# A decoder layer on one Trainium2 core: the product with the value weights, from the whole 128x128 block to its two diagonal 64x64 blocks

## The chip, the core and the metric

The kernel runs on one core of a Trainium2 chip. The metric is the device time of one execution in microseconds (us). Before the change the median of three runs is 2440.58 us (2440.55 to 2442.27).

## The reference, cut to what matters

For each of 16 sequences (256 tokens, 2048 features) the reference computes a causal sigmoid attention, a linear cross attention with 8 heads of 64 channels, and a routed low-rank feed-forward, each followed by a layer norm. The change touches the cross attention. There `k` and `v` are the same tensor `ctx`, and per head (cut from the reference):

```
kh = einsum('bcn,oc->bon', k, Wk) -> 8 heads of 64;  softmax over the 2048 positions
vh = einsum('bcn,oc->bon', v, Wv) -> 8 heads of 64
context = einsum('bhdn,bhen->bhde', kh, vh)          # 64 x 64 for each head
out = einsum('bhde,bhdn->bhen', context, softmax(qh) * SCALE)
out = einsum('bcn,oc->bon', out.reshape(b, 512, -1), Wo) + bo
```

A context of one head multiplies the keys of that head with the values of that head only.

## The kernel before, in words

The kernel never builds the values. For each pair of heads (index `h` 0 to 3, 128 of the 512 channels) it forms G = softmaxed keys times `ctx` transposed (128 x 256), and then multiplies G with the value weights. So one 128x128 product per pair holds the two wanted 64x64 contexts on its diagonal and two unwanted ones beside it.

The code is raw: each engine has its own list of instructions, written out by hand in one function per engine, and semaphores tie the lists together. A loop `rounds` runs over the sequences; in each round `heads(i)` does the attention and the keys, `linear(i)` the queries and the output. PSUM has eight banks; `bank_full[b]` counts filled uses, `bank_free[b]` emptied ones, and `full`, `freed`, `free` turn a stage's name into a wait.

The chain that the change touches runs once per pair and round, 64 times in all:

- `g_scale` (L827, ScalarE) brings G from PSUM into `gs`.
- `mt(i, h, 0)` (L480, TensorE): two 128x128 transposes of `gs` into PSUM.
- `gt_copy` (L832, ScalarE): the result into `gt` (128 x 2 x 128).
- `mt(i, h, 1)` (L483, TensorE): two accumulating fp32 matmuls, `wv` columns of the pair as the stationary operand, `gt` as the moving one, result 128x128.
- `cx_mask` (L1331, VectorE): the result times `pairmask`, which is 1 on the two diagonal blocks and 0 beside them, into `cx`.
- `mt(i, h, 2)` (L486, TensorE): `cx` times the output weights `wo`, 128x256.
- `m_add` (L1337), `m_hi_part` (L837), `m_lo_part` (L1342): bias, then a split into two parts for later matmuls.

Where these steps stand in TensorE's list differs with the pair. For `h` = 0 and 1 the three `mt` steps stand between the column chunks of the key projection of the next pair (`kproj`, through `three`, L403 to L405: three matmuls for one product). For `h` = 2, `mt(i, 2, 1)` stands between two parts of `context` of pair 3, after the transposes L447, and before `q_product(i, 1)`. For `h` = 3 they stand at the start of `linear`: `mt` 0, a query product, `mt` 1, the four transposes of L595, `mt` 2. On VectorE `cx_mask(i, 0)` stands after `probs`, `xd_make` and `key_min(i, 1, 0)`; `cx_mask(i, 3)` stands first in `linear`, ahead of `q_min_sub(i, 3)`.

GpSimd builds the constants at the start, `pairmask` among them (L1064 to L1068), each with a wait for the one before (`link`).

Of the kernel before, what the change touches and what calls it, by code (L numbers as in the profile page):

```python
# [10 lines left out]
ALU = mybir.AluOpType  # L11
AX = mybir.AxisListType

P = 128
B, T, D = 16, 256, 2048
H, HD = 4, 512
CT_, NT_, DT_ = T // P, D // P, HD // P
HID, LH, LD = 512, 8, 64
# [15 lines left out]
def bank_of(stage, n, m=0):  # L34

    return {"qk": 4, "av": 6 + m, "k": m, "g": 3 if n == 3 else 5, "mt": 4 if n < 3 else 7,
            "et": m % 2 if n < 2 else (5, 1, 6, 7)[m] if n == 2 else 6 + m % 2,
            "q": n % 3, "qt": 3 + n % 2, "y": 5 + 2 * (n % 2), "yt": 6,  # L40
            "x2t": (7, 6, 4)[n % 3], "zt": n % 3, "zmid": 3, "rowa": 3, "mid": 5, "midt": 3, "gated": 5, "delta": (2, 3, 2, 3, 6, 7, 5, 4)[n % 8]}[stage]
# [65 lines left out]
def build(nc, x, xt, ctx, ctxt, b_cols, wqt, wkt, wvt, wot, bo, g, art, bt, out):  # L107
    with ExitStack() as stack:
        def sb(name, shape, dt=F32):
            return stack.enter_context(nc.sbuf_tensor(name, shape, dt))  # L110

        def sem(name):
            return stack.enter_context(nc.semaphore(name))
# [4 lines left out]
        wv = sb("wv", [P, CT_, HID])  # L118
# [5 lines left out]
        bo8 = sb("bo8", [P, T])  # L124
        ident = sb("ident", [P, P])
        halfmask = sb("halfmask", [P, 3, P])
        pairmask = sb("pairmask", [P, P])
        before = sb("before", [P, E, E])
        minus_half = sb("minus_half", [P, 2])
        g16 = sb("g16", [P, CT_])  # L130
# [19 lines left out]
        gt = sb("gt", [P, CT_, P])  # L150
        cx = sb("cx", [P, P])
# [35 lines left out]
        def bank(stage, n=0, m=0):  # L187
            return ps[bank_of(stage, n, m)]

        bank_full = [sem(f"bank_full{b}") for b in range(8)]  # L190
        bank_free = [sem(f"bank_free{b}") for b in range(8)]
# [4 lines left out]
        def full(i, stage, n=0, m=0):  # L196
            return bank_full[bank_of(stage, n, m)], use_number(i, stage, n, m)

        def freed(i, stage, n=0, m=0):
            return bank_free[bank_of(stage, n, m)], use_number(i, stage, n, m)  # L200
# [22 lines left out]
        kmax_step, kmax_ready = sem("kmax_step"), sem("kmax_ready")  # L223
        kden_step, krden_ready = sem("kden_step"), sem("krden_ready")
        et_hi, g_chunk = sem("et_hi"), sem("g_chunk")
        m_hi, m_lo = sem("m_hi"), sem("m_lo")
        ln_stats = [sem(f"ln_stats{k}") for k in range(3)]
        ln_var = [sem(f"ln_var{k}") for k in range(3)]
        ln_rstd = [sem(f"ln_rstd{k}") for k in range(3)]
# [162 lines left out]
        def _(pe):  # L392
            mm = nc.tensor.matmul

            def free(i, stage, n=0, m=0):

                v = use_number(i, stage, n, m) - 1
                if not (isinstance(v, int) and v <= 0):
                    pe.wait_ge(bank_free[bank_of(stage, n, m)], v)
# [73 lines left out]
            def mt(i, h, s):  # L473

                free(i, "mt", h, s)
                dst = bank("mt", h, s)
                if s == 0:
                    pe.wait_ge(*freed(i, "g", h))
                    for k in range(CT_):
                        last = nc.tensor.transpose(dst[:, k * P:(k + 1) * P], gs[:, k * P:(k + 1) * P], ident[:])  # L480
                elif s == 1:
                    for k in range(CT_):
                        last = mm(dst[:, 0:P], wv[:, k, h * P:(h + 1) * P], gt[:, k, :], start=k == 0,  # L483
                                  stop=k == CT_ - 1)
                else:
                    last = mm(dst[:, 0:T], cx[:], wo[:, h, :], start=True, stop=True)  # L486
                last.then_inc(bank_full[bank_of("mt", h, s)], 1)
# [94 lines left out]
            def linear(i, nxt):  # L582
                for s in range(3, NT_ + 7):
                    if s == 3:
                        mt(i, 3, 0)
                    if s < NT_:
                        q_product(i, s)
                    if s == 3:
                        mt(i, 3, 1)
# [9 lines left out]
                    if s == 3:  # L599
                        mt(i, 3, 2)  # L600
# [444 lines left out]
        def _(pool):  # L1045
# [3 lines left out]
            def link(ins):  # L1049
                made[0] += 1  # L1050
                ins.then_inc(pool_made, 1)
                pool.wait_ge(pool_made, made[0])
# [5 lines left out]
                                    pattern=[[-1, P]], channel_multiplier=1).then_inc(ident_made, 1)  # L1058
            link(nc.gpsimd.memset(halfmask[:], 0.5))
            for b in (0, 2):  # L1060

                link(nc.gpsimd.affine_select(out=halfmask[:, b, :], in_=halfmask[:, b, :], compare_op=ALU.is_ge,
                                             fill=0.0, base=0, pattern=[[1, P]], channel_multiplier=-1))
            link(nc.gpsimd.memset(pairmask[:], 1.0))  # L1064

            link(nc.gpsimd.affine_select(out=pairmask[:, 0:LD], in_=pairmask[:, 0:LD], compare_op=ALU.is_ge,
                                         fill=0.0, base=LD - 1, pattern=[[0, LD]], channel_multiplier=-1))
            link(nc.gpsimd.affine_select(out=pairmask[:, LD:P], in_=pairmask[:, LD:P], compare_op=ALU.is_ge,  # L1068
                                         fill=0.0, base=-LD, pattern=[[0, LD]], channel_multiplier=1))
            link(nc.gpsimd.memset(before[:], 1.0))  # L1070
            link(nc.gpsimd.affine_select(out=before[:], in_=before[:], compare_op=ALU.is_gt, fill=0.0, base=0,
                                         pattern=[[1, E], [-1, E]], channel_multiplier=0))
# [124 lines left out]
        def _(dve):  # L1197
            v = nc.vector
            done = [0]

            def link(ins):

                done[0] += 1
                ins.then_inc(setup_dve, 1)
                dve.wait_ge(setup_dve, done[0])
# [122 lines left out]

            def cx_mask(i, h):
                dve.wait_ge(*full(i, "mt", h, 1))  # L1330
                v.tensor_tensor(cx[:], bank("mt", h, 1)[:, 0:P], pairmask[:],  # L1331
                                ALU.mult).then_inc(bank_free[bank_of("mt", h)], 1)

            def m_add(i, h):

# [158 lines left out]
            def linear(i, nxt):  # L1494
                ahead = {7: lambda: xd_make(nxt, 0, [0]), 8: lambda: xd_make(nxt, 0, [1]),
                         9: lambda: xd_make(nxt, 1, [0]), 12: lambda: xd_make(nxt, 1, [1])}
                cx_mask(i, 3)
                q_min_sub(i, 3)
                m_add(i, 3)
# [51 lines left out]
            def heads(i, ffn):  # L1551
# [36 lines left out]
                if not ffn:  # L1588
                    out_scales()
                key_min(i, 1, 0)  # L1590
                cx_mask(i, 0)
                key_min(i, 1, 1)
                key_min(i, 1, 2)
# [29 lines left out]
                for c in range(CH):  # L1623
                    key_min(i, 2, c)
                    if c == 1:
                        cx_mask(i, 1)
                    if c == 2:
                        m_add(i, 1)
                    if ffn and c > 0:
                        ffn_add(i, 3 + c)  # L1630
                        if c < 3:
                            ffn_stats(i, 3 + c)
# [143 lines left out]
```

## Time and profile before

| | before |
|---|---|
| median of three runs | 2440.58 us |
| the profiled execution | 2442.27 us |
| its span, first to last instruction | 2440.5 us |
| TensorE matmul busy | 2392.4 us (98%), 15308 records |
| VectorE busy | 1889.0 us (77%) |
| ScalarE busy | 1502.4 us (62%) |
| GpSimd busy | 1032.9 us (42%) |

"PE" is TensorE's matmul side, "PEld" its weight loads, which run beside the matmuls. DVE is VectorE, ACT ScalarE, POOL GpSimd. An fp32 matmul shows as two records, a weight load and a matmul each; a transpose, or a matmul of fp32r operands, as one. A record of PE lasts longer than the distance to the next record, since matmuls are pipelined and their ends are modelled; the chain of waits shows distances instead, and so what each one takes of TensorE's time. One round takes some 148 us.

### The profile page before, as it was taken

How to read it: one execution, taken by the hardware profiler on the slowest of the kernel's cores; microseconds unless marked ns; L12 is line 12 of the kernel's file. 1: busy time of each engine (PE TensorE's matmuls, PEld its weight loads, DVE VectorE, ACT ScalarE, POOL GpSimd, SP SyncE). 2: the span in 40 equal slices, each digit the busy share in tenths (PEclk: the TensorE clock that was granted, in tenths of full speed). 3: DMA queues.
4: the chain of work that ended last, by engine and by line, in shares of the span. 5: the costliest groups of instructions: out<-in, count | busy, mean ns of one | idle time of the engine just before them, and what ended most of it. 6: DMA issues, size and time to landing. Idle time of an engine off the chain costs nothing.

```text
span 2440.5 us, 49989 instructions
## 1 busy us (share of the span) xinstructions
PE 2392.4 (98%) x15308; PEld 2076.0 (85%) x15308; DVE 1889.0 (77%) x4439; ACT 1502.4 (62%) x4776; POOL 1032.9 (42%) x835
## 2 busy tenths in 40 slices
PE   7999999999999999999999999999999999999996
PEld 5798888989889888888988889888898888988886
DVE  6687778787787887877877778777878778788777
ACT  4574856748467483764838557485674846748374
POOL 5361543615336162451624526154361533616331
PEclk9999999999999999999999999999999999999998
DMA  5021121221212211131202212112122121221100
GB/s 206 31 96 42 61 82 70 96 78 36 70 70 96 78 44 62 70 104 70 78 27 88 87 70 93 43 60 84 70 96 78 37 70 70 96 78 42 64 36 35
DMA packets 51333, 174.70 MB, mean 72 GB/s; under 512 B 5024, under 2 KB 5152, under 8 KB 47008
## 3 DMA queue, kind: packets, MB, share of 16 engines
q1 hardware_dynamic: 51104, 171.65, 20.1%
q8 instruction: 143, 2.34, 0.4%
q14 instruction: 86, 0.70, 0.1%
HBM read 138.08 MB, written 33.55 MB: 70 GB/s over the span
## 4 chain that ended last, share of the span: by engine, by line
PE 55%; issue 21%; POOL 17%; ACT 4%; DVE 2%; POOLq 1%; DMA 0%; ACTq 0%; SPq 0%; DVEq 0%
PE bank L403 10%; PE bank L405 10%; PE bank L404 10%; POOL e_buf L1131 8%; PE bank L414 7%; PE bank L425 7%; PE bank L447 3%; POOL c_part L1116 3%; POOL c_part L1081 3%; POOL yr L1136 3%; PE bank L569 2%; PE bank L495 2%; ACT e_buf L809 2%; PE bank L628 1%; ACT c_part L869 1%
## 5 line engine op out<-in xcount | busy, mean ns | idle before, releaser
L881 ACT ACTIVATE e_buf<-bank,qmin 128x64 f32<-128x64 f32 x1024 | 310.5, 325 | 146.9 <-DVE e_buf L1452 145.7
L1131 POOL TENSOR_TENSOR e_buf<-e_buf,qrden 128x512 f32<-128x512 f32 x256 | 268.1, 1050 | 226.9 <-DVE qrden L1467 221.2
L403 PE MATMUL bank<-m_part,t_part 128*128 128x256 f32 x1024 | 311.3, 304 | 4.6 <-DVE t_part L1476 2.3
L403 PE MATMUL bank<-ct_part,t_part 128*128 128x256 f32 x1024 | 307.8, 301 | 1.2
L404 PE MATMUL bank<-ct_part,t_part 128*128 128x256 f32 x1024 | 289.0, 282 | 0.0
L405 PE MATMUL bank<-ct_part,t_part 128*128 128x256 f32 x1024 | 288.9, 282 | 0.0
L404 PE MATMUL bank<-m_part,t_part 128*128 128x256 f32 x1024 | 288.9, 282 | 0.0
L405 PE MATMUL bank<-m_part,t_part 128*128 128x256 f32 x1024 | 288.6, 282 | 0.0
L1325 DVE TENSOR_TENSOR t_part<-bank,t_part 128x512 fp32r<-128x512 f32 x256 | 173.7, 689 | 126.8 <-ACT t_part L820 124.7
L820 ACT ACTIVATE t_part<-bank 128x512 fp32r<-128x512 f32 x256 | 149.7, 598 | 167.6 <-PE bank L405 140.0
L1126 POOL TENSOR_TENSOR rstd<-ve,minus_half 128x2 f32<-128x2 f32 x47 | 32.4, 690 | 516.7 <-DVE ve L1366 514.0
L1116 POOL TENSOR_TENSOR c_part<-xa,c_part 128x1024 fp32r<-128x1024 f32 x64 | 153.8, 2403 | 192.9 <-ACT c_part L869 192.9
L1443 DVE TENSOR_REDUCE qmin<-bank 128x8 f32<-128x512 f32 x256 | 175.1, 684 | 75.4 <-PE bank L405 73.6
L1103 POOL TENSOR_TENSOR xv<-xa,vb 128x512 f32<-128x512 f32 x128 | 164.4, 1300 | 161.0 <-PE bank L425 156.9
L881 ACT ACTIVATION_READ_ACCUMULATOR e_buf<-bank,qmin 128x1 f32 x1024 | 221.9, 217 | 0.0
L403 PE MATMUL bank<-c_part,wk 128*128 128x512 f32 x512 | 214.6, 419 | 6.6 <-DVEq L1238 6.6
L403 PE MATMUL bank<-wq,c_part 128*128 128x512 f32 x512 | 212.9, 416 | 3.5 <-POOL c_part L1116 3.5
L1089 POOL TENSOR_TENSOR ct_part<-raw,ct_part 128x1024 fp32r<-128x1024 f32 x64 | 153.2, 2393 | 147.9 <-ACT ct_part L791 144.9
L809 ACT ACTIVATE e_buf<-bank,knmax 128x512 f32<-128x512 f32 x256 | 173.3, 685 | 64.8 <-DVE knmax L1310 64.8
L403 PEld LDWEIGHTS bank<-m_part,t_part 128*128 128x128 f32 x1024 | 193.8, 189 | 14.7 <-DVE t_part L1476 8.2
L405 PE MATMUL bank<-wq,c_part 128*128 128x512 f32 x512 | 203.0, 396 | 0.0
L405 PE MATMUL bank<-c_part,wk 128*128 128x512 f32 x512 | 202.8, 396 | 0.0
(171 smaller groups left out, 7092.4 us busy)
## 6 DMA issues: line engine op xcount, KB each, us to landing
xt_buf<-in_xt SPq DMA_DIRECT2D x64, 512.0 KB, 6.1
xa<-in_x SPq DMA_DIRECT2D x64, 512.0 KB, 4.8
raw<-in_ctxt SPq DMA_DIRECT2D x64, 512.0 KB, 3.6
raw<-in_ctx SPq DMA_DIRECT2D x62, 512.0 KB, 4.7
out<-x SPq DMA_DIRECT2D x31, 1024.0 KB, 3.9
x<-in_ctx SPq DMA_DIRECT2D x2, 512.0 KB, 7.3
x<-in_bt SPq DMA_DIRECT2D x1, 1024.0 KB, 8.0
out<-x SPq DMA_DIRECT2D x2, 512.0 KB, 3.1
```

The lines of the kernel that those rows point to most:

```text
L403: mm(dst, stat(HI), mov(HI), start=first, stop=False)
L404: mm(dst, stat(HI), mov(LO), start=False, stop=False)
L405: return mm(dst, stat(LO), mov(HI), start=False, stop=last)
L414: last = mm(dst[:, s * T:T + s * P], xt_buf[:, h % 2, dt, s * P:(s + 1) * P], xd[:, h % 2, dt, s * P:T], start=dt == 0 and s == 0, stop=dt ...
L425: last = mm(bank("av", h, t)[:, :], prob[:, h % 2, s + t, :], xv[:, h % 2, s, :], start=s == 0, stop=s == t)
L809: activation(e_buf[:, c * 512:(c + 1) * 512], bank("k", h, c)[:, :], ACT.Exp, bias=knmax[:], scale=-1.0, accum_out=kden4[:, c:c + 1]).then ...
L881: one = activation(e_buf[:, o + h * LD:o + (h + 1) * LD], bank("q", s)[:, h * LD:(h + 1) * LD], ACT.Exp, bias=qmin[:, s % 2, h:h + 1], sca ...
L1103: tt(xv[:, h % 2, t, :], xa[:, t, cols], vb[:, cols], ALU.mult).then_inc(xv_made, 1)
L1116: tt(c_part[:, LO, :, c * 512:(c + 1) * 512], xa[:, :, c * 512:(c + 1) * 512], c_part[:, HI, :, c * 512:(c + 1) * 512].bitcast(F32), ALU.s ...
L1131: tt(v, v, qrden[:, n % 2, :].unsqueeze(2).to_broadcast([P, LH, LD]), ALU.mult).then_inc(q_norm, 1)
L1325: v.tensor_tensor(t_part[:, c % 2, LO, :], bank("et", h, c)[:, :], t_part[:, c % 2, HI, :].bitcast(F32), ALU.subtract).then_inc(bank_free[ ...
L1443: v.tensor_reduce(qmin[:, s % 2, :], src, AX.X, ALU.min).then_inc(q_min, 1)
```

## The change

The fp32 product of `mt(i, h, 1)` becomes, for each of the two contraction tiles, two matmuls of 128x64 by 64 columns, one for each diagonal block; their outputs lie on partitions 0 to 63 and 64 to 127, so each uses one half of the array's columns. A semaphore instruction (an increment that nobody waits for) stands between the wait for the bank and the first of them. `cx_mask` becomes two copies of 64x64 blocks into `cx`, of which the rest is set to zero once at the start; `pairmask` is gone.

```diff
@@ mt, s == 1, TensorE
+                    pe.sem_inc(cx_order, 1)
                     for k in range(CT_):
-                        last = mm(dst[:, 0:P], wv[:, k, h * P:(h + 1) * P], gt[:, k, :], start=k == 0,
-                                  stop=k == CT_ - 1)
+                        for o in (0, LD):
+                            last = mm(dst[o:o + LD, o:o + LD], wv[:, k, h * P + o:h * P + o + LD],
+                                      gt[:, k, o:o + LD], start=k == 0, stop=k == CT_ - 1)
@@ constants, GpSimd
-            link(nc.gpsimd.memset(pairmask[:], 1.0))
-            link(nc.gpsimd.affine_select(out=pairmask[:, 0:LD], in_=pairmask[:, 0:LD], compare_op=ALU.is_ge,
-                                         fill=0.0, base=LD - 1, pattern=[[0, LD]], channel_multiplier=-1))
-            link(nc.gpsimd.affine_select(out=pairmask[:, LD:P], in_=pairmask[:, LD:P], compare_op=ALU.is_ge,
-                                         fill=0.0, base=-LD, pattern=[[0, LD]], channel_multiplier=1))
+            link(nc.gpsimd.memset(cx[:], 0.0))
@@ cx_mask, VectorE
-                v.tensor_tensor(cx[:], bank("mt", h, 1)[:, 0:P], pairmask[:],
-                                ALU.mult).then_inc(bank_free[bank_of("mt", h)], 1)
+                for o in (0, LD):
+                    last = v.tensor_copy(cx[o:o + LD, o:o + LD], bank("mt", h, 1)[o:o + LD, o:o + LD])
+                last.then_inc(bank_free[bank_of("mt", h)], 1)
```

## Rows read from the trace of the kernel before

**Rows 1.** The page: busy time by engine, and the span in 40 slices (tenths).

```profile
PE 2392.4 (98%) x15308; PEld 2076.0 (85%) x15308; DVE 1889.0 (77%) x4439; ACT 1502.4 (62%) x4776; POOL 1032.9 (42%) x835
...
PEclk9999999999999999999999999999999999999998
```

**Rows 2.** Waits of TensorE's loads, whole span: waiter, releaser, total us, times, longest.

```profile
PEld bank L486 <- DVE cx L1331: 9.8, 32, 2.7
...
PEld bank L480 <- ACT gs L827: 7.5, 15, 0.5
...
PEld bank L403 <- POOL c_part L1116: 7.0, 15, 0.5
```

**Rows 3.** Chain of waits, 942 to 947 us, pair 0: start, us, what.

```profile
943.73 0.24 PE bank L405
943.97 0.44 PE bank L483 x4
944.42 0.23 PE bank L403
...
945.82 0.55 PE bank L486 x2
```

**Rows 4.** Chain of waits, 968 to 976 us, pair 1.

```profile
969.34 0.22 PE bank L480 x2
...
970.96 0.44 PE bank L483 x4
...
973.26 0.43 PE bank L486 x2
```

**Rows 5.** Chain of waits, 920 to 934 us: the two 68-column transposes.

```profile
931.27 0.13 PE bank L549 x2
```

**Rows 6.** Groups by form: shapes xcount | busy us, mean ns | idle before, releaser.

```profile
L480 PE MATMUL bank<-ident,gs 128*128 128x128 f32 x128 | 25.2, 278 | 1.1 <-ACT gs L827 0.2
...
L1331 DVE TENSOR_TENSOR cx<-bank,pairmask 128x128 f32<-128x128 f32 x64 | 18.3, 285 | 24.1 <-PE bank L483 24.1
...
L1286 DVE TENSOR_SCALAR row_sums<-bank 128x68 f32<-128x68 f32 x1 | 0.2, 229 | 3.1 <-PE bank L542 3.1
```

**Rows 7.** Timeline around pair 0, 942 to 949 us: start, us, engine, line, [idle before <-releaser].

```profile
942.66 0.63 DVE L1416 SCALAR_TENSOR_TENSOR ybuf<-md,gdif 128x64 f32<-128x64 f32 x4
...
943.68 1.13 DVE L1261 TENSOR_SCALAR xd<-xt_buf,dcol 128x256 f32<-128x256 f32 x4
...
944.73 0.68 DVE L1307 TENSOR_REDUCE kmax<-bank 128x1 f32<-128x512 f32 x1
...
945.34 0.28 DVE L1331 TENSOR_TENSOR cx<-bank,pairmask 128x128 f32<-128x128 f32 x1
...
945.66 0.30 PEld L486 LDWEIGHTS bank<-wo,cx 128*128 128x128 f32 x2 [0.29 <-DVE cx L1331]
```

**Rows 8.** Timeline around pair 3, 1004 to 1011 us.

```profile
1004.89 0.48 ACT L827 ACTIVATE gs<-bank,krden 128x256 f32<-128x256 f32 x1
...
1005.42 0.20 PEld L480 LDWEIGHTS bank<-ident,gs 128*128 128x128 f32 x2 [0.50 <-ACT gs L827]
...
1007.42 0.47 PEld L595 LDWEIGHTS bank<-ident,e_buf 128*128 128x128 f32 x4
...
1007.73 0.29 DVE L1331 TENSOR_TENSOR cx<-bank,pairmask 128x128 f32<-128x128 f32 x1 [0.38 <-PE bank L483]
...
1008.07 0.30 PEld L486 LDWEIGHTS bank<-wo,cx 128*128 128x128 f32 x2 [0.19 <-DVE cx L1331]
```

**Rows 9.** Line L478: the separate wait of TensorE's list ahead of step 0.

```profile
L478 PEldq EVENT_SEMAPHORE  x49: 51/51/51, 40.9 to 2348.0; - x49
```

**Rows 10.** Timeline of the start, 0 to 12 us.

```profile
3.06 0.20 POOL L1064 MEMSET pairmask<- 128x128 f32 x1
...
4.39 0.10 POOL L1073 MEMSET minus_half<- 128x2 f32 x1
...
10.07 0.29 PEld L403 LDWEIGHTS bank<-c_part,wk 128*128 128x128 f32 x1 [6.74 <-DVEq L1238]
```

More of the change, by code:

```diff
@@ L126, in build @@
         halfmask = sb("halfmask", [P, 3, P])
-        pairmask = sb("pairmask", [P, P])
         before = sb("before", [P, E, E])
@@ L225, in build @@
         et_hi, g_chunk = sem("et_hi"), sem("g_chunk")
-        m_hi, m_lo = sem("m_hi"), sem("m_lo")
+        m_hi, m_lo, cx_order = sem("m_hi"), sem("m_lo"), sem("cx_order")
         ln_stats = [sem(f"ln_stats{k}") for k in range(3)]
```

## The prediction, made before the changed kernel ran

> **What bounds the kernel now.** First the page's busy times and slices: TensorE is busy 98% of the span at full granted clock, VectorE 77% [rows 1]. So whatever is added to TensorE's own stream is added to the time, unless TensorE would have stood waiting at that place. Next the waits of TensorE: outside the start they are few, some 10 us for `cx`, 7.5 us for `gs`, 7.0 us for `c_part` [rows 2]. Two of the three are on the path through the changed steps or right behind it. Last the chain of waits, since it shows distances and not modelled durations: the product with the value weights takes 0.44 us of the stream, four records of 0.11 us [rows 3, 4]. 64 such products are 28.2 us, 1.2% of the time; that is all that the TensorE part of the change can play with.
>
> **What passes on from each pair.** For pairs 1, 2 and 3 I take every 0.1 us of the product as 0.1 us of the time. Pair 1: TensorE runs through, with no wait ahead of L486 (0.43 us, its bare streaming) [rows 4]. Pair 2: TensorE next waits 0.50 us for `gs` [rows 8], 15 times in 16 rounds [rows 2], but ScalarE writes `gs` behind exponentials that need the query product standing behind the changed product in TensorE's list, so that wait moves along. Pair 3: product, `cx`, L486 follow one another with only four transposes between, and TensorE then waits 0.19 us [rows 8]. Pair 0 is different: VectorE reaches `cx` at 945.34, 0.9 us after the product ended at 944.41, behind its own queue of small operations, `xd` and a key minimum [rows 3, 7]. L486 then takes 0.55 us in place of 0.43, so 0.12 us of the stream is lost to that wait [rows 3, 4]. A faster product gives nothing there, and a slower one is free up to 0.12 us.
>
> **The product itself.** After the change there are four fp32 matmuls, so eight records of 64 columns by 64. The nearest row is the pair of 68-column transposes, 0.13 us for two, 0.065 each at most [rows 5]. Scaled between that and the 0.11 us of 128 columns, 64 columns come to about 0.058 us (0.11 - 0.052, as the columns are half). One after the other, eight take 0.47 us: nothing won, 0.03 lost. If the two halves of the array work at once, the order of issue still matters: block A's two records must follow each other, block B's first can run beside A's second, B's second beside the next of A. Counted so, the eight records need five slots, 0.29 us; with perfect overlap four, 0.23 us. So the bounds before any price of changing the tiling are 0.23 and 0.47 against 0.44.
>
> **The change of tiling.** No row shows TensorE going from the whole array to halves and back. Below it is bounded by nothing: the loads of the halves prefetch like the others (0). The nearest row of a lost prefetch is L486 in pair 0 against pair 1: a load that isn't ahead of its matmul costs 0.12 us [rows 3, 4]. Above, the matmul before must also run out of the array: a 128-column record lasts 0.278 us where it takes 0.11 of the stream [rows 4, 6], so a tail of 0.17, and with the load 0.29 us. This is paid at entry and at exit, so 0, 0.24 or 0.58 us per product. I take 0.24: the kernel's own prefetch is the first thing to be lost when the load belongs to another layout of the array. With five slots the product then takes 0.29 + 0.24 = 0.53 us, 0.09 more than now.
>
> A rule of the Trainium skill speaks against this change. "TensorEngine Tiling (Array Packing)", section "Tiling Modes", says that changing the tiling mode, other than changing the tile, drains the engine. No row here shows it. By it the dearer price of 0.58 would stand, by the gain that the same page allows for two tiles the lower bound of the product; the first is a rival below.
>
> **The increment.** It takes over the wait for the bank, as a separate instruction in TensorE's queue. The separate waits ahead of step 0 are the nearest: 51 ns each [rows 9], and in pair 1 the two transposes behind one still take 0.22 us, their bare streaming [rows 4]. So it is hidden by the queue: 0. Queued behind it are the eight loads and matmuls and the key projection or transposes. If it did stop the prefetch, it would cost the same exposed load, 0.12 us, that I already charge at entry; the two are not added. Below nothing it can't go, as it removes no work.
>
> **`cx` in two copies.** Now one operation of 0.285 us [rows 6]. The nearest to one copy is the 68-column read of PSUM, 0.229 us [rows 6]; four small operations in a row take 0.63 us where one lasts some 0.22, so they follow each other by 0.137 [rows 7]. Two copies end 0.137 + 0.229 = 0.366 us after the start, 0.08 later. Bounds: 0.46 us if they don't overlap (+0.17), and 0.22 if the copies are lighter and overlap well (-0.07), as they read one operand and not two. I take +0.08. It is on the path where L486 waits for `cx`: pairs 0 and 3, the 32 waits of [rows 2]. 32 x 0.08 = 2.6 us (-2.2 to +5.4). In pairs 1 and 2 `cx` is ready long ahead of L486. VectorE's queue behind `cx` moves by 0.08 too; in pair 0 a key minimum stands there, in pair 3 the minimum of a query product.
>
> **The start.** GpSimd loses a mask built in three operations and gains a memset: about 0.5 us at 3 us into the span. The first key product waits for VectorE's split of the key weights until 10.07 [rows 10], while the constants are done at 4.49. Nothing changes: 0. If that cover went, it would be worth at most 0.5 us.
>
> **The sum.** Products: 48 x 0.09 = 4.3 us; pair 0's 0.09 is inside the free 0.12. Copies: 2.6 us. Increment and start: 0. Together +6.9 us on the profiled execution's 2442.27 us, so 2449.2; it stands 1.7 us above the median of the runs, and on the median it is 2447.5 us, 0.28% slower. If the halves don't overlap but the change costs the same, the product is 0.71 us: 48 x 0.27 + 16 x 0.15 + 2.6 = 18.0, or 2458.6. With the copies' bounds this case covers 2443 to 2461. About 0.2%, 4.9 us, is what the runs can tell from no change.
>
> **Rivals.**
>
> 1. *Nothing overlaps and nothing is paid for the change of layout.* Product 0.47: 48 x 0.03 + 2.6 = +4.0 us, 2444.6, within 0.2%. For it: the records of L480, L483 and L403 follow without a gap though their operands and types differ [rows 3, 4], so TensorE changes kind freely; and each narrow record needs its own load. Against it: the halves have their own rows of output and might run together.
>
> 2. *The halves overlap and the change is free: faster.* One mechanism at one place, the product at pairs 1, 2 and 3: 0.29 or 0.23 in place of 0.44. 48 x 0.15 = 7.2 or 48 x 0.21 = 10.1 us gained, less 2.6 of the copies: 2436.0 to 2433.1, middle 2434.5. It decides as soon as entry and exit together cost under 0.1 us. For it: prefetch across different kinds of matmul now costs nothing. Against it: no row has halves at all.
>
> 3. *The array runs out at each change.* 0.58 us per product: with five slots 0.87, 0.43 more; 48 x 0.43 + 16 x 0.31 + 2.6 = +28.2, 2468.8; without overlap 1.05 us, +39. The rule cited above is this one. For it: the tail of 0.17 is in every record of the trace, and emptying the array can't cost less than it. Against it: a full stop is the strongest reading, and a queue that may load ahead may hide half.
>
> 4. *The increment blocks TensorE until the work ahead has finished*, or the copies turn out light (-2.2): other small mishaps in either direction, no more than 5 us.
>
> **How the numbers follow.** My case 0.34, rival 1 0.24, rival 2 0.20, rival 3 0.17, the rest 0.05. Faster by over 0.2% (below 2435.7): most of rival 2, with light copies, 0.18. Within 0.2% (to 2445.5): the rest of rival 2, most of rival 1 and the low edge of mine, 0.35. Slower: 0.47. The range leaves out the top half of rival 3 and the bottom of rival 2: 2434 to 2467. My case's own range is 2443 to 2461.
>
> **What would show each step.** In the chain of waits after, "L483's" successor with eight records: 0.53 us confirms the sum, 0.23 to 0.29 rival 2, 0.47 rival 1, over 0.8 rival 3. The first load of the product should start only when the matmul ahead has streamed (it now starts with the L405 ahead of it); if it starts with it, the price at entry is wrong. The first load behind the product shows the same for the exit. The two copies: 0.37 us from the first one's start to the last one's end, and the wait of L486 for `cx` up from 9.8 us by about 2.6. If that wait grows by more, VectorE was the step I mis-sized. If TensorE's waits for `gs` and `c_part` shrink or grow by what the product changes, it didn't pass on to the time, and the 48 is wrong.

## The result: 2466.7 us, 1% slower

The changed kernel takes 2466.7 us (median of 4, 2466.32 to 2467.01) against 2440.64 us; the ratio is 1.0103 (1.0089 to 1.0117). The forecast was slower, 2447.5, range 2434 to 2467. The direction held and the range held by 0.3 us; the size did not, as 26 us came where the sum had 6.9. The time also lies 2 us from rival 3 (2468.8), but what rival 3 described is not what the trace shows.

The page of the changed kernel's profile, first busy time by engine, then the DMA queues (packets, MB, share of 16 engines):

```profile
PE 2403.2 (97%) x15564; PEld 2064.5 (84%) x15564; DVE 1896.1 (77%) x4503; ACT 1502.2 (61%) x4776; POOL 1033.3 (42%) x833
...
PEclk9999999999999999999999999999999999999998
...
q8 instruction: 143, 2.34, 0.4%
q14 instruction: 157, 1.29, 0.2%
```

The same two queues in the kernel before:

```profile
q8 instruction: 143, 2.34, 0.4%
q14 instruction: 86, 0.70, 0.1%
```

Against [rows 1], TensorE's busy time rises by 11 us and the granted clock is the same. One line that nobody reads first has nearly doubled: queue 14, which loads instructions in blocks of 8 KB, has 157 packets and not 86. That is 71 more: five for each of the 14 jumps back that a loop of 15 rounds makes, and one.

Next the chain of waits around pair 1 after (start, us, what), the answer to [rows 4]. Line numbers differ a little between kernels: the product with the value weights is L484 here and L483 before. Below it stands the row behind the product in the trace before.

```profile
978.71 0.24 PE bank L404
978.95 0.38 PE bank L484 x8
979.33 0.66 PE bank L570 x2
```

```profile
971.40 0.47 PE bank L569 x2
```

The eight records take 0.38 us in place of 0.44, and the two fp32r matmuls behind them 0.66 where in the trace before the same pair took 0.47. So the product is 0.06 shorter and what follows it 0.19 longer: 0.13 us lost in all. The forecast for this pair was 0.09. The forecast's sign for the price at entry came too, as the timelines show, before and after:

```profile
970.55 0.40 PE L405 MATMUL bank<-c_part,wk 128*128 128x512 f32 x1
970.56 0.65 PEld L483 LDWEIGHTS bank<-gt,wv 128*128 128x128 f32 x4
```

```profile
978.55 0.40 PE L404 MATMUL bank<-c_part,wk 128*128 128x512 f32 x1
978.88 0.31 PEld L484 LDWEIGHTS bank<-gt,wv 128*64 128x64 f32 x8 [0.37 <-issue]
```

Before, the first load of the product starts with the matmul ahead of it; after, it starts 0.33 us later.

Then the waits (waiter, releaser, total us, times, longest), TensorE's against [rows 2]:

```profile
PEld bank L487 <- DVE cx L1328: 28.4, 32, 2.7
...
DVE cx L1328 <- issue: 21.3, 14, 1.7
...
PE bank L487 <- DVE cx L1328: 19.6, 15, 2.3
...
PEld bank L484 <- issue: 18.4, 48, 1.2
...
PEld bank L479 <- ACT gs L828: 7.5, 15, 0.5
...
PEld bank L402 <- POOL c_part L1112: 4.6, 15, 0.5
```

The loads' wait for `cx` went from 9.8 to 28.4 us, with the count of 32 unchanged. The matmul side shows the same wait 15 times, 19.6 us in all; one of them is the first product's, 2.3 us, which the kernel before has too (2.2), so 14 are new, of 1.2 us each. VectorE itself stands before `cx` 14 times, 1.5 us each, for "issue", which means that no other engine released it. The timeline of pair 3, against [rows 8], shows where:

```profile
1015.28 0.42 DVE L1449 TENSOR_TENSOR e_buf<-bank,qmin 128x256 f32<-128x256 f32 x1
1015.45 0.31 PEld L484 LDWEIGHTS bank<-gt,wv 128*64 128x64 f32 x8 [0.36 <-issue]
1015.45 0.45 PE L484 MATMUL bank<-gt,wv 128*64 128x64 f32 x8
1015.83 0.66 PE L596 MATMUL bank<-ident,e_buf 128*128 128x128 f32 x4
1017.26 0.46 DVE L1328 COPY cx<-bank 64x64 f32<-64x64 f32 x2 [1.55 <-issue]
1017.77 0.30 PEld L487 LDWEIGHTS bank<-wo,cx 128*128 128x128 f32 x2 [1.52 <-DVE cx L1328]
```

The product ends at 1015.90 and VectorE has had nothing to do since 1015.70, yet its first copy starts at 1017.26. The same step of the last round, which stands behind the loop and not in it, has no such hole:

```profile
2375.65 0.45 PE L484 MATMUL bank<-gt,wv 128*64 128x64 f32 x8
2376.14 0.46 DVE L1328 COPY cx<-bank 64x64 f32<-64x64 f32 x2 [0.32 <-PE bank L484]
```

`cx_mask(i, 3)` is the first work of `linear`, and `linear` opens the body of the loop: it is what VectorE meets right after the jump back. The body runs 15 times, the first time by falling in, so there are 14 jumps back. Three things in the data point one way (the doubled loading, 14 holes for 14 jumps, the place of the hole), and none of them is the tiling of TensorE. A fourth is in the same trace: a packet of queue 14 starts 1.95 to 2.14 us ahead of the first copy in each of the 14 (at 1015.12 for the copy at 1017.26). In VectorE's program the loop's head is instruction 163 and its end 589 before, 166 and 596 after: three instructions more ahead of it and four inside (positions here are counted in the built program).

The Trainium skill has the mechanism, in "Runtime: NRT & Kernel Launch", section "Instruction fetch mechanics": an engine other than TensorE holds 512 instructions, prefetch runs straight on, and a taken branch whose target is out of the window has to wait for it. The trace agrees on the wait, 1.5 us at each jump. It differs on the block: the page has 16 KiB, and queue 14 moves 0.70 MB in 86 packets, 8 KB each.

### The profile page after: what moved, and what is told of

Same layout as the page of the kernel before. It is cut to its first block, busy times and chain, and to the rows that moved or that the text cites. A ratio compares the mean times of both kernels' runs of the same rounds, so it can differ in the third digit from the quotient of the medians.

```text
span 2465.1 us, 50627 instructions
## 1 busy us (share of the span) xinstructions
PE 2403.2 (97%) x15564; PEld 2064.5 (84%) x15564; DVE 1896.1 (77%) x4503; ACT 1502.2 (61%) x4776; POOL 1033.3 (42%) x833
## 4 chain that ended last, share of the span: by engine, by line
PE 54%; issue 22%; POOL 17%; ACT 4%; DVE 2%; POOLq 1%; DMA 0%; ACTq 0%; SPq 0%; DVEq 0%
PE bank L402 10%; PE bank L404 10%; PE bank L403 10%; POOL e_buf L1127 8%; PE bank L413 7%; PE bank L424 7%; PE bank L446 3%; POOL c_part L1112 3%; POOL c_part L1077 3%; POOL yr L1132 3%; PE bank L570 2%; PE bank L496 2%; ACT e_buf L810 2%; PE bank L629 1%; ACT c_part L870 1%
```

## Experiments

### Whose stall is it: code, product or length

Three theories: F, code loading that depends on where the loop's code lies; P, VectorE learns late of a product in halves; L, the loop has become too long. The first four kernels ran on one chip with its own runs of the kernel before (2442.98 us); the later ones ran on two others (2442.1 and 2442.2), so that ratios compare better than times.

**e1_pad8.** The kernel before, its loop untouched:

```diff
                 alpha_and_dcol()
+                for _ in range(8):
+                    link(v.memset(ln_gate[:], 0.0))
```

> The kernel before, with eight more small operations (each with its wait) in VectorE's list ahead of the loop, done once, some 1 us of work beside the load of the key weights; the loop itself is untouched, its code only lies eight instructions later. Theory F (VectorE's stall of 1.3 us at pair 3, 14 or 15 times in the trace after, is the loading of its own code when it jumps back to the head of the loop, and comes from where that code lies): 2440.6 + 14 or 15 x 1.3 = 2459 to 2461 us, with L1331's wait of about 1.5 us at pair 3 in each round of the loop and about twice the packets in the instruction queue that moves 8 KB blocks (86 before, 157 after). Rival P (the stall belongs to the product in halves, whose end VectorE learns late): within 1 us of before, as there is no such product. Rival L (it is the number of instructions in the loop, 426 before and 430 after, and not where they lie): also within 1 us of before.

Measured: 2447.9 us, ratio 1.0020 (1.0011 to 1.0030).

```profile
q14 instruction: 157, 1.29, 0.2%
...
PEld bank L486 <- DVE cx L1331: 17.9, 32, 2.7
...
1011.11 0.29 DVE L1331 TENSOR_TENSOR cx<-bank,pairmask 128x128 f32<-128x128 f32 x1 [0.86 <-PE bank L483]
```

(The queues, TensorE's waits, and pair 3 in the timeline. A hole as short as this one the profile puts down to the product, L483, for which VectorE waits too.) The packets are exactly those of the changed kernel, with no instruction added to the loop: P and L fall for the loading. But the idle time is 0.86 against 0.38 in [rows 8], 0.5 us more and not 1.2, and the cost 5 us and not the 19 expected. F was right on the cause and wrong on the size.

**e2_after_trim.** The changed kernel with VectorE's set-up shortened by eight instructions; head at 158, end at 588, the loop's 430 instructions unchanged:

```diff
-                link(v.tensor_scalar(alpha[:], alpha[:], 1.0 / HD, None, ALU.mult))
-                link(v.tensor_scalar(tmp, w, 0.0, None, ALU.is_ge))
-                link(v.tensor_scalar(tmp, tmp, 2.0, -1.0, ALU.mult, ALU.add))
...
+                link(v.tensor_scalar(tmp, w, 0.0, 2.0 / HD, ALU.is_ge, ALU.mult))
+                link(v.scalar_tensor_tensor(cols[:].rearrange("p v (h k) -> p v h k", h=H),
+                                            cols_tmp[:].rearrange("p v (h k) -> p v h k", h=H), -1.0 / HD,
+                                            alpha[:].unsqueeze(3).to_broadcast([P, 3, H, DT_]), ALU.add, ALU.mult))
```

> The changed kernel, with eight instructions fewer in VectorE's list ahead of the loop (scale factors folded into neighbouring operations, two signals carried by an operation instead of standing alone); the loop has the same 430 instructions, and now ends one instruction earlier than in the kernel before. Theory F: the stall at pair 3 is gone, 2466.7 - 19 = 2447 to 2449 us, 8 KB instruction packets back near 86. Rival P: no change, 2466 us, as the product is the same. Rival L: no change either, 2466 us.

Measured: 2451.23 us, ratio 1.0033 (1.0020 to 1.0045). Queues, waits, and pair 3:

```profile
q14 instruction: 86, 0.70, 0.1%
...
PEld bank L487 <- DVE cx L1322: 10.8, 32, 2.7
...
1012.89 0.46 DVE L1322 COPY cx<-bank 64x64 f32<-64x64 f32 x2 [0.33 <-PE bank L484]
```

Loading and hole are gone while the whole change is in place. From 1.0103 to 1.0033 is 0.7%, 17 us. The traces say the same: one round of the loop takes 151.13 us in the changed kernel and 149.90 here, and 14 x 1.23 is 17 us, so it isn't the shorter set-up as such. Two thirds of the loss had nothing to do with what the change does, only with seven instructions more in VectorE's list.

**e3_whole_copies.** The changed kernel with the product on the whole array:

```diff
-                    pe.sem_inc(cx_order, 1)
                     for k in range(CT_):
-                        for o in (0, LD):
-                            last = mm(dst[o:o + LD, o:o + LD], wv[:, k, h * P + o:h * P + o + LD],
-                                      gt[:, k, o:o + LD], start=k == 0, stop=k == CT_ - 1)
+                        last = mm(dst[:, 0:P], wv[:, k, h * P:(h + 1) * P], gt[:, k, :], start=k == 0,
+                                  stop=k == CT_ - 1)
```

> The changed kernel with the product on the whole array as before (off-diagonal blocks computed and not copied), but with the two copies, so VectorE's code is that of the changed kernel. Theory F: the stall stays, and the copies cost 0.17 us on pairs 0 and 3 (32 x 0.17 = 5.4): 2440.6 + 19 + 5.4 = 2463 to 2466 us. Rival P: only the copies, 2444 to 2446 us. Rival L (loop length): as F.

Measured: 2463.93 us, ratio 1.0086 (1.0069 to 1.0103). The hole is there (1.37 us in one round, 20.8 us in 14 waits) without any product in halves. P falls for the stall too. L is not told from F here, but e1 and e2 had refuted it.

**e4_tiled_mask.** The product in halves, the multiplication by the mask kept:

```diff
+                    pe.sem_inc(cx_order, 1)
                     for k in range(CT_):
-                        last = mm(dst[:, 0:P], wv[:, k, h * P:(h + 1) * P], gt[:, k, :], start=k == 0,
-                                  stop=k == CT_ - 1)
+                        for o in (0, LD):
+                            last = mm(dst[o:o + LD, o:o + LD], wv[:, k, h * P + o:h * P + o + LD],
+                                      gt[:, k, o:o + LD], start=k == 0, stop=k == CT_ - 1)
```

> The kernel before with the product in halves (and the increment ahead of it), and the one multiplication by the mask kept, so VectorE's code is exactly that of the kernel before. Theory F: only the product's own price, 0.12 us for pairs 1, 2 and 3 and little for pair 0: 48 x 0.12 = 6, so 2446 to 2448 us. Rival P: the product brings its stall with it, 2465 us.

Measured: 2446.42 us, ratio 1.0011 (1.0001 to 1.0021), or 2.7 us, with 86 packets. The forecast for the halves alone was 4.3 us, inside this interval. Where they cost is another matter. This is pair 3 in the trace of e4, and its wait for `cx`:

```profile
1008.65 0.40 PE L405 MATMUL bank<-wq,c_part 128*128 128x512 f32 x1
1008.97 0.31 PEld L485 LDWEIGHTS bank<-gt,wv 128*64 128x64 f32 x8 [0.36 <-issue]
...
1009.85 0.67 PE L488 MATMUL bank<-wo,cx 128*128 128x256 f32 x2
```

```profile
PEld bank L488 <- DVE cx L1333: 2.8, 3, 2.5
```

And the same two matmuls in the kernel before:

```profile
1006.86 0.39 PE L405 MATMUL bank<-wq,c_part 128*128 128x512 f32 x1
...
1008.08 0.70 PE L486 MATMUL bank<-wo,cx 128*128 128x256 f32 x2
```

From the matmul ahead of the product to the one on `cx` it is 1.20 us in e4 and 1.22 before: the wait of 0.19 us in [rows 8] is gone, and it has paid for the halves. In the loads' waits, 9.8 us in 32 have become 2.8 in 3. Laid side by side, TensorE's records of the two traces lose 0.12 us around each pair 1, 0.13 around pair 2, 0.02 around pair 0 and nothing around pair 3.

Between e4 and e2 lie the copies: 0.0022, 5.4 us; at 32 places that is 0.17 each. The intervals are some 2.5 us wide to either side, but the traces agree: the same comparison gives 0.15 us at each pair 0 and 0.21 at each pair 3. So 2.7 + 5.4 + 17 = 25 of the 26 us are named. That sum is the way from before over e4 and e2 to after, and so closes by itself; the check on it is e3, which has copies and stall and no halves: 0.0086, 21 us, where 5.4 + 17 = 22.

### How long the stall is

**e5_pad4** and **e14_pad2** are e1 with four and two operations; **e10_after_pad5** is the changed kernel with five.

> The kernel before with four more small operations in VectorE's list ahead of the loop instead of eight, so the loop ends at instruction 593, between 589 (before, no second loading) and 596 (changed kernel, loading in each round). If the code is cut into blocks of 128 instructions and the last block begins between 589 and 593, this run shows some 157 packets of 8 KB and 2445 to 2448 us, as with eight; if it begins after 593, 86 packets and 2441 us. The rival, that the cost grows smoothly with each instruction, gives half of the eight's +5 us and some 120 packets.

> The changed kernel with five more small operations ahead of the loop, so the head of the loop lies at instruction 171, where it lay with eight operations added to the kernel before (stall of 0.5 us), and not at 166 (stall of 1.3 us). If the place of the head sets how long the stall is, VectorE loses 0.5 and not 1.3 us at pair 3: 2466.7 - 12 = 2454 to 2457 us. If it is the two copies that stand first in the loop in place of one multiplication, nothing changes: 2465 to 2468 us.

> The kernel before with two more small operations ahead of the loop, so the loop ends at instruction 591, between 589 (86 packets, no stall) and 593 (157 packets, stall of 2.4 us). If a block of VectorE's code begins between 591 and 593: 86 packets and 2441 us. If it begins at 590 or 591: 157 packets, and a stall of at least 2.4 us, as still fewer instructions lie between the border and the jump: 2475 to 2490 us.

Measured: e5 2482.05 us, 1.0167 (1.0150 to 1.0184); e10 2455.51 us, 1.0058 (1.0041 to 1.0074); e14 2484.59 us, 1.0172 (1.0157 to 1.0188). All three load 157 packets. VectorE's first operation after the jump, in e5, e14 and e10:

```profile
1025.73 0.29 DVE L1331 TENSOR_TENSOR cx<-bank,pairmask 128x128 f32<-128x128 f32 x1 [2.81 <-issue]
```

```profile
1025.28 0.29 DVE L1331 TENSOR_TENSOR cx<-bank,pairmask 128x128 f32<-128x128 f32 x1 [3.04 <-issue]
```

```profile
1011.03 0.46 DVE L1328 COPY cx<-bank 64x64 f32<-64x64 f32 x2 [0.49 <-PE bank L484]
```

Two harmless operations, run once, cost 42 us; eight cost 5. Sorted by where the loop ends:

| loop ends at | kernel | idle before `cx`, pair 3, one round | 8 KB packets | against before |
|---|---|---|---|---|
| 588 | e2 (copies) | 0.33 us | 86 | 1.0033 |
| 589 | before (mask) | 0.38 | 86 | 1 |
| 591 | e14 (mask) | 3.04 | 157 | 1.0172 |
| 593 | e5 (mask) | 2.81 | 157 | 1.0167 |
| 596 | after (copies) | 1.55 | 157 | 1.0103 |
| 597 | e1 (mask) | 0.86 | 157 | 1.0020 |
| 601 | e10 (copies) | 0.49 | 157 | 1.0058 |

The packets are a step between 589 and 591, which refutes the rival of a smooth cost. The stall is highest just past the step and then falls. e10 told position from kind: with the same two copies at the head of the loop, five instructions of shift bring the hole from 1.55 to 0.49. Its range was 2454 to 2457 us, if the place sets the stall. It is the place of the end and not of the head, as its expectation had it: e1 and e10 both have the head at 171, and e1's hole is 0.48 us longer than that of the kernel before, e10's 0.16 longer than that of e2. e14's expectation held, 2475 to 2490 us. e5's missed by 35 us, as it took the loading for the cost; what is paid is only the part of the loading that VectorE's remaining work doesn't cover.

The traces show that part. In e14, e5, after and e1 a packet of queue 14 starts 2.0 us (1.95 to 2.14) ahead of the first `cx` operation, whatever the hole. Against the end of VectorE's last operation in the loop it starts 0.8 us later in e14, 0.7 later in e5, 0.5 earlier in after, 1.1 earlier in e1 and 3.2 earlier in e10: the further the loop reaches past the step, the sooner the loading begins, and with 3.2 us of lead nearly all of it is covered. An explanation that fits, argued and not shown: up to 589 the loop lies within four blocks of 8 KB that stay loaded; beyond, a fifth pushes the block of the head out, and so on round the loop, which makes five loads a round. The reloading of the head starts when VectorE passes the border, and the instructions between border and jump cover it.

In e14 and e5 a second price comes on top. TensorE stands idle 2.6 us for `cx` (to 1025.62 in the round of e14 shown), and soon after it is busy again, at 1027.0, its granted clock falls to the lower of its two levels, 1.2 GHz, for 3.4 us. That happens in ten rounds of e14's trace; such a round takes about 1.1 us longer than the others (152.8 against 151.7). So some 11 of e14's 42 us are the clock's. The page of the changed kernel shows no such fall.

### What the halves cost and win

**e6_tiled_twice.** e4 with the four matmuls issued twice:

```diff
-                    for k in range(CT_):
+                    for _ in range(2):
+                      for k in range(CT_):
```

> The product in halves with the mask kept, and the whole group of four matmuls issued twice into the same place (the second overwrites the first): 16 records in place of 8, still one entry and one exit. Theory O (the halves work at once): eight records more cost 0.25 us, on pairs 1, 2 and 3 in full and on pair 0 nearly so, 48 to 64 x 0.25 = 12 to 16 us over the single group, 2457 to 2461 us. Rival (no overlap, the 0.38 of the chain holds no price of entry): 0.38 to 0.47 us, 24 to 30 us more, 2469 to 2476 us.

Measured: 2458.65 us, ratio 1.0076 (1.0060 to 1.0093), 12 us over e4 by the medians and 16 by the ratios. The chain of waits at pair 1:

```profile
975.42 0.61 PE bank L486 x16
976.04 0.66 PE bank L572 x2
```

Eight more records add 0.61 - 0.38 = 0.23 us, 0.029 each. [Rows 5] has 0.065 for a record hardly wider, so two run at a time, with no slot lost: the four slots of the forecast, not the five. The single records say so too: they start in pairs, 0.007 us apart, and the pairs follow each other by 0.058. The rest of the 0.38 is the entry, 0.15 us, and behind the halves stands the exit, 0.19. Each lies between the 0.12 us of a load that isn't prefetched and the sum of tail and load, 0.29, and near the tail alone, 0.17; which of them it is made of stays open. That disposes of rival 3, whose price was the 0.29 twice: 0.23 + 0.34 = 0.57 us per product, not 0.87. By the rule of the Trainium skill that the forecast cited ("TensorEngine Tiling (Array Packing)", section "Tiling Modes"), the engine drains at a change of mode. The trace agrees as far as a price at both changes is there, 0.34 us together.

**e8_no_inc.** e4 without `pe.sem_inc(cx_order, 1)`:

> The product in halves with the mask kept, and without the increment ahead of it: the wait for the bank is then carried by the first load. If the entry price (some 0.15 us of the 0.38 in the chain, from the doubled product) is the change of layout, nothing changes: 2445 to 2447 us and still 48 waits of 0.37 us ahead of the first load. If the increment stops the loads from running ahead, the entry is free and the product costs 0.15 us less, 48 x 0.15 = 7 us: 2438 to 2440 us.

Measured: 2444.88 us, ratio 1.0015 (1.0005 to 1.0024); the eight records still take 0.38 us and what follows 0.66. Its interval overlaps that of e4 at the same chain. The increment costs nothing that can be seen.

**e7_by_block.** e4 with the two loops exchanged, `for o` outside and `for k` inside:

> The product in halves with the mask kept, the four matmuls in the order block A tile 0, block A tile 1, block B tile 0, block B tile 1. My slots of the prediction: A's four records one after the other, B's first beside A's last, seven slots of 0.055, 0.39 us in place of five; against the order of the change 0.1 us more per product: 48 to 64 x 0.1 = 5 to 6 us more, 2451 to 2453 us. The rival, that the queue sends each half its records freely: as with the other order, 2446 us.

```profile
970.83 0.39 PE bank L485 x8
971.22 0.66 PE bank L571 x2
```

(The chain at pair 1.) Measured: 2446.5 us, ratio 1.0018 (1.0009 to 1.0028). The order of issue makes 0.01 us, where slots counted in order gave 0.1. The rival holds: the records start in pairs here as well, 0.013 us apart. How the queue does it stays open.

### A version that beats both

**e11_fill.** The first try, on the kernel before:

```diff
                 q_product(i, 1)
-                mt(i, 2, 2)
                 context(i, 3, 3)
                 q_product(i, 2)
+                mt(i, 2, 2)
```

> Not the change, but a use of what the traces show: in the kernel before, step 2 of pair 2 (L486, 0.43 us of TensorE) moves behind the third query product, right ahead of the transposes that wait 0.50 us for gs; VectorE's and ScalarE's steps on its result move behind the work on the second query product. If gs comes as before after the second query product, the 0.43 us fill the wait, 15 or 16 times: 2441 - 6.5 = 2434 to 2436 us. Rival: the key sums or m_part come late instead, and the wait moves to the first output product: 2440 to 2443 us.

Measured: 2441.28 us, ratio 0.9999 (0.9989 to 1.0009); L480 still waits 7.0 us for `gs`. The mistake is in the expectation: L486 stood behind the second query product already, so TensorE had the same work between that product and the wait.

**e12_fill2.** Now L483 too leaves the stretch ahead of the second query product (VectorE's `cx_mask`, `m_add` and ScalarE's `m_hi_part` of pair 2 follow in their lists):

```diff
                 context(i, 3, 1, (3, 3))
-                mt(i, 2, 1)
                 context(i, 3, 2)
                 q_product(i, 1)
-                mt(i, 2, 2)
+                mt(i, 2, 1)
                 context(i, 3, 3)
                 q_product(i, 2)
+                mt(i, 2, 2)
```

> The kernel before with the whole-array product; of pair 2, step 1 (L483) moves behind the second query product and step 2 (L486) behind the third, so 0.44 us leave the stretch ahead of the second query product, on whose result gs waits, and fall between it and the transposes that wait 0.50 us for gs. If gs comes a fixed time after the second query product, the wait shrinks by 0.44, 15 times: 2434 to 2436 us, and L480's wait for gs falls from 7.5 us to about 1. Rival: gs comes late for another reason (ScalarE's own queue), and the time stays at 2440 to 2443 us.

Measured: 2438.16 us, ratio 0.9984 (0.9975 to 0.9993). TensorE's loads at pair 3, the answer to [rows 8]:

```profile
1001.44 0.42 PEld L486 LDWEIGHTS bank<-wo,cx 128*128 128x128 f32 x2
1001.89 0.36 PEld L480 LDWEIGHTS bank<-ident,gs 128*128 128x128 f32 x2
```

L480 has no bracket any more: the wait of 0.50 us is filled, and 7.5 us of waiting for `gs` are off the list. Of the 6.6 us expected some 4 show (0.24 us of 0.44 in each round); where the rest went stays open. The version beats both kernels, the one before by 0.16%: little, but its interval does not reach 1.

## Why the forecast was right in sign and wrong in size

1. *TensorE bounds the kernel, and pairs 1 to 3 pass on what they lose.* TensorE bounds it, pairs 1 and 2 pass it on and pair 0 hides it, as forecast. Pair 3 does not: in e4 it loses nothing, since TensorE's wait for `cx` there shrinks by what the halves take, so the 48 should have been 32. The forecast had named such a sign for the waits for `gs` and `c_part`, and none for `cx`.
2. *The halves.* Five slots of 0.058, 0.29 us, was the wrong count: 0.23, perfect overlap, in either order. The 0.058 was loosely scaled, as the straight line through its two rows gives 0.062 for 64 columns; four slots at 0.058 are what was measured.
3. *The change of layout.* Priced at 0.24 from the load that isn't prefetched; measured 0.34. With the 0.23 the product is 0.57 where 0.53 was forecast. That the two errors nearly cancel is luck.
4. *The increment and the start.* The increment costs nothing (e8). For the start no run stands alone; the first key product's load starts at 9.90 us after and 10.07 before, so nothing was lost there, as forecast.
5. *Two copies.* This term was too small: +0.08 with overlap, and the upper bound of +0.17 is what they cost (0.46 us for two in the trace, 0.285 for one before). 5.4 us in place of 2.6. The row behind the +0.08 was of another kind: the four operations of [rows 7] follow each other at 0.137 us, and these two copies out of PSUM at 0.23.
6. *What was not in the sum.* The step that failed is VectorE's: it was priced at 0.08 us per `cx` and nothing else. The code of the change, seven instructions in VectorE's list, was priced nowhere, neither in the sum nor in a rival, and it is 17 us. The forecast's own sign tells it: the wait for `cx` was to grow by 2.6 us and grew by 18.6. Steps 1 to 5 as measured add to 8.1 us (e2), against 6.9 forecast, and that is near partly by luck: too many pairs in step 1 stand against too short a price in step 5.

That the time lies inside the range, by 0.3 us, and near rival 3's 2468.8 is a coincidence: rival 3 wanted its 28 us from TensorE's array, and 17 of the 26 came from where VectorE's program lay.

## What to carry to other kernels

Count the instructions that a change adds to each engine's list, ahead of a loop as well as inside, and compare the packets of the instruction queues of the two traces before explaining anything else. Here a first operation after the jump that waited for "issue" in each round, and not in the copy outside the loop, was the engine loading its own code. If it appears, move the code by a few instructions before judging the change. Half-array products overlapped fully here but cost about 0.34 us for going there and back. With 0.44 us shrinking to 0.23, the gain meets that price at some 0.7 us of whole-array work (an estimate from these figures), so they pay only in groups longer than that.

## What the runs showed of the hardware

- Two small operations, executed once, made the kernel 42 us slower (e14), by where the loop's code then lay.
- VectorE's first operation after a jump whose code had to be loaded came 2.0 us after a packet of the instruction queue started (1.95 to 2.14 us in e14, e5, e1 and after).
- After TensorE had stood idle 2.6 us its granted clock fell to 1.2 GHz for 3.4 us in ten rounds of e14, 1.1 us of time each.
- Two column halves run at the same time also when one half's matmuls are all issued first: 0.39 against 0.38 us for the eight records.
- Going from the whole array to halves cost 0.15 us and back 0.19, less than the 0.17 us tail and a load each time (0.29).
